# Moving the operand splits, the out-projection pieces and the first weight tiles of a fused attention and MLP kernel

### What is the reference?

```
def reference(x, wq, wk, wv, wo, gate_w, up_w, down_w, gate_scale, up_scale, down_scale):
    # x: (4, 512, 512); wq (2048, 512), wk and wv (512, 512), wo (512, 2048)
    xn = _layernorm(x, axis=-1)
    # attention: 16 query heads, 4 key/value heads of 128, rope on q and k,
    # then a causal linear attention whose scores decay by exp(-lam * distance)
    s = _L0_attn_ref(xn, wq, wk, wv, wo)
    # MLP with weights rounded to float8_e4m3fn, inner width 1536
    #   gate = silu((xn @ q(gate_w)) * gate_scale); up = (xn @ q(up_w)) * up_scale
    #   ffn  = ((gate * up) @ q(down_w)) * down_scale
    g = _silu(_L0_ffn_ref(xn, gate_w, up_w, down_w, gate_scale, up_scale, down_scale))
    return x + s * g
```

### Which lines change?

Three things are moved, and no arithmetic is dropped. (1) In the first projections of the attention, the splits of f (`fuse_hi` on ScalarE, `fuse_rest` on GpSimd) are put one or two places earlier. (2) In a step, out-projection pieces 0, 1 and 2 are put behind query projections 3, 4 and 5, VectorE collects them inside its own loop over the query tiles (`after`), and piece 3 stands between the state and the scores; piece 2 uses bank 1 instead of 4. The score blocks are reordered, so that those of heads 0 and 1 come first, and each score block waits for its own heads alone. (3) For the first batch the gate and up products of two weight tiles, instead of one, are done ahead of the transposes of the second batch; the pieces of those two tiles are loaded and rounded first.

```diff
--- before.py
+++ after.py
@@ -24,13 +24,13 @@
-BLOCKS = [(3, 0, HG, 3, 1), (2, 0, 2, 2, 2), (2, 2, 2, 2, 2), (0, 0, HG, 1, 1), (1, 0, HG, 1, 1), (0, 0, HG, 0, 1)]
+BLOCKS = [(2, 0, 2, 2, 2), (2, 2, 2, 2, 2), (3, 0, HG, 3, 1), (0, 0, HG, 1, 1), (1, 0, HG, 1, 1), (0, 0, HG, 0, 1)]
 NBL = len(BLOCKS)
...
           (slice(0, HG), slice(P, 2 * P)), (slice(0, HG), slice(0, P))]
-ODONE = [1, 2, 4, 5]
-OF_BLOCK = [None, 0, 1, 2, 2, 3]
+ODONE = [2, 2, 4, 5]
+OF_BLOCK = [0, 1, None, 2, 2, 3]
 NOT = len(OTILES)
@@ -53,9 +53,9 @@
 GU = 2 * KT * P
-PIECES = [(m, c * KT * P, (c + 1) * KT * P) for m in range(SLABS) for c in range(PARTS)] + [(m, 0, WHOLE) for m in range(SLABS, MT)]
+PIECES = [(m, c * KT * P, (c + 1) * KT * P) for m, c in ((0, 0), (0, 1), (1, 0), (1, 1), (0, 2), (1, 2))] + [(m, 0, WHOLE) for m in range(SLABS, MT)]
 NPIECES = len(PIECES)
-UNITS = [(s, m) for m in range(MT) for s in (0, 1)] + [(s, m) for s in (2, 3) for m in range(MT)]
+UNITS = [(s, m) for s in (0, 1) for m in range(SLABS)] + [(s, m) for m in range(SLABS, MT) for s in (0, 1)] + [(s, m) for s in (2, 3) for m in range(MT)]
 NU = len(UNITS)
@@ -142,7 +142,7 @@
         proj_ps = [bank[4], bank[5], bank[0], bank[1], bank[2], bank[4]]
-        out_ps = [bank[5], bank[0], bank[4], bank[5]]
+        out_ps = [bank[5], bank[0], bank[1], bank[5]]
         st_ps = bank[3]
@@ -208,7 +208,9 @@
         def ready(m, down=False):
-            return PARTS * m + PARTS if m < SLABS else PARTS * SLABS + 2 * (m - SLABS) + (2 if down else 1)
+            if m < SLABS:
+                return 2 * SLABS + m + 1 if down else 2 * m + 2
+            return PARTS * SLABS + 2 * (m - SLABS) + (2 if down else 1)
         def run_steps(eng, step):
             def group(g, final):
@@ -258,13 +260,13 @@
             sp.dma_start(ident[:], ident_in).then_inc(ident_sem, 16)
-            load_piece(0)
-            load_piece(1)
+            for q in range(2 * SLABS):
+                load_piece(q)
+            sp.dma_start(scale_sb[:], scales).then_inc(const_in, 16)
             for i in range(TT, 2 * TT):
                 load_x(i)
-            sp.dma_start(scale_sb[:], scales).then_inc(const_in, 16)
             sp.dma_start(k_decay[:], k_decay_tab).then_inc(k_decay_in, 16)
-            for q in range(2, SLABS * PARTS):
+            for q in range(2 * SLABS, SLABS * PARTS):
                 load_piece(q)
@@ -409,19 +411,24 @@
                 norm_hi(i)
+            w_floor(2)
+            w_floor(3)
             act.wait_ge(const_in, 16)
             silu_gate(0, 0)
-            w_floor(2)
+            silu_gate(0, 1)
             fuse_hi(0)
...
                 norm_hi(i)
-            for q in range(PARTS, 2 * PARTS):
-                w_floor(q)
+            w_floor(4)
+            fuse_hi(1)
+            w_floor(5)
             silu_gate(1, 0)
-            w_floor(2 * PARTS)
-            for m in range(1, MT):
+            w_floor(6)
+            silu_gate(1, 1)
+            w_floor(7)
+            for m in range(SLABS, MT):
                 silu_gate(0, m)
@@ -572,10 +579,11 @@
             fuse_hi(first + 2)
-            projections(0, {1: [lambda: fuse_hi(first + 3)], "k": [lambda: fuse_hi(first + 4)],
-                            3: [lambda: fuse_hi(first + 5), lambda: fuse_hi(first + 6)],
-                            4: [lambda: fuse_hi(first + 7), lambda: fuse_hi(first + 8)],
-                            QK: [lambda: fuse_hi(first + 9), lambda: fuse_hi(first + 10), lambda: fuse_hi(first + 11)],
+            projections(0, {1: [lambda: fuse_hi(first + 3), lambda: fuse_hi(first + 4)],
+                            "k": [lambda: fuse_hi(first + 5)], 2: [lambda: fuse_hi(first + 6)],
+                            3: [lambda: fuse_hi(first + 7), lambda: fuse_hi(first + 8)],
+                            4: [lambda: fuse_hi(first + 9), lambda: fuse_hi(first + 10)],
+                            QK: [lambda: fuse_hi(first + 11)],
                             "state": [lambda: gates(NB - 1)]})
@@ -634,7 +642,7 @@
                 if m >= 1:
-                    dve.wait_ge(w_ready, q - PARTS + 1 if m < SLABS else ready(m - 1, down=True))
+                    dve.wait_ge(w_ready, (q if c0 >= GU else q - 1) if m < SLABS else ready(m - 1, down=True))
                 dve.tensor_scalar(mag[:, c0:c1].bitcast(I32), wst[:, m % WRING, c0:c1].bitcast(I32),
@@ -684,26 +692,31 @@
             w_round(1)
+            w_exponent(2)
+            w_exponent(3)
             for i in range(TT):
...
             mean_var(2)
-            w_exponent(2)
+            w_round(2)
+            w_round(3)
+            inv_std(2)
             dve.wait_ge(const_in, 16)
             fuse(0, 0)
-            inv_std(2)
-            w_round(2)
-            for q in range(PARTS, 2 * PARTS):
-                w_exponent(q)
+            w_exponent(4)
+            fuse(0, 1)
             for i in range(TT, 2 * TT):
                 norm_lo(i)
-            w_round(PARTS)
-            w_round(PARTS + 1)
+            w_round(4)
+            w_exponent(5)
             fuse(1, 0)
-            w_round(PARTS + 2)
-            w_exponent(2 * PARTS)
-            for m in range(1, MT):
+            w_round(5)
+            w_exponent(6)
+            fuse(1, 1)
+            w_round(6)
+            w_exponent(7)
+            for m in range(SLABS, MT):
                 if m + 1 < MT:
@@ -795,7 +808,7 @@
-            def projections(n, g, tables=None, beside={}):
+            def projections(n, g, tables=None, beside={}, after={}):
@@ -815,6 +828,8 @@
                         q_decay_head(n, r - 2)
+                    for other in after.get(r, ()):
+                        other()
                 qk_rest(n, QK - 1)
@@ -877,6 +892,11 @@
             def step(n, g, b, start=False, edge=False, final=False, last=False):
+                def collect(u):
+                    accumulate(n, g, b, u)
+                    if final and u < KT - 1:
+                        finish(n, b, u)
+
                 for t in range(HEAD, NBL):
@@ -900,20 +920,16 @@
                         beside = {r: [lambda h=h: ow_split_lo(g, h) for h in hs] for r, hs in ((0, (0, 1, 2)), (1, (3,)))}
-                    projections(n + 1, g + 1 if edge else g, g + 1 if edge else None, beside)
+                    after = {r: [lambda u=r - 2: collect(u)] for r in (2, 3, 4)}
+                    projections(n + 1, g + 1 if edge else g, g + 1 if edge else None, beside, after)
                 if last:
...
                     return
-                for u in range(KT):
-                    if u == 2:
-                        st_rest(n + 1)
-                    if u == KT - 1:
-                        for t in range(HEAD):
-                            decay_block(n + 1, t)
-                    accumulate(n, g, b, u)
-                    if final and u < KT - 1:
-                        finish(n, b, u)
+                st_rest(n + 1)
+                for t in range(HEAD):
+                    decay_block(n + 1, t)
+                collect(KT - 1)
@@ -991,11 +1007,11 @@
             fuse_rest(first + 1)
-            fuse_rest(first + 2)
-            projections(0, {1: [lambda: fuse_rest(first + 3), lambda: fuse_rest(first + 4)],
-                            "v": [lambda: fuse_rest(first + 5), lambda: fuse_rest(first + 6)],
-                            4: [lambda: fuse_rest(first + 7), lambda: fuse_rest(first + 8)],
-                            VD + QK: [lambda: fuse_rest(first + 9), lambda: fuse_rest(first + 10), lambda: fuse_rest(first + 11)]})
+            projections(0, {1: [lambda: fuse_rest(first + 2), lambda: fuse_rest(first + 3), lambda: fuse_rest(first + 4)],
+                            2: [lambda: fuse_rest(first + 5), lambda: fuse_rest(first + 6)],
+                            "v": [lambda: fuse_rest(first + 7), lambda: fuse_rest(first + 8)],
+                            4: [lambda: fuse_rest(first + 9), lambda: fuse_rest(first + 10)],
+                            VD + QK: [lambda: fuse_rest(first + 11)]})
             for t in range(HEAD):
@@ -1033,7 +1049,7 @@
                     if s == 0:
-                        pe.wait_ge(w_ready, PARTS * m + side + 1 if m < SLABS else ready(m))
+                        pe.wait_ge(w_ready, 2 * m + side + 1 if m < SLABS else ready(m))
                     elif m == 0:
@@ -1068,10 +1084,13 @@
                         last.then_inc(gu_done, 1)
+            for m in range(1, SLABS):
+                gate_up(UNIT[0, m])
             for i in range(TT, 2 * TT):
                 ln_transpose(i)
-            gate_up(UNIT[1, 0])
-            for m in range(1, MT):
+            for m in range(SLABS):
+                gate_up(UNIT[1, m])
+            for m in range(SLABS, MT):
                 gate_up(UNIT[0, m])
@@ -1107,8 +1126,10 @@
                     pe.wait_ge(rot_d, (tile + 1) // 2 - 1)
-                elif tile < 2:
-                    pe.wait_ge(acc_d, (n - 1) * KT + 3 + tile)
+                elif tile == 0:
```

(46 more changed lines are left out.)

### Where does the old version spend its time?

One profiled execution on the slowest core, in us unless ns is written; L12 is line 12 of the kernel. 1 busy time (PEld: TensorE's weight loads), 2 busy tenths in 40 slices (PEclk: granted clock), 3 DMA queues, 4 the chain that ended last, 5 costly groups with the idle time before them and its releaser, 6 DMA issues.

```text
span 988.6 us, 12631 instructions
## 1 busy us (share of the span) xinstructions
PE 919.1 (93%) x4192; PEld 758.2 (77%) x4192; DVE 628.4 (64%) x875; ACT 426.8 (43%) x725; POOL 415.1 (42%) x299
## 2 busy tenths in 40 slices
PE   4899999999986899999999999999999999898986
PEld 3688888888865778787787877878778787686866
DVE  7877632112233384867968668778684786869686
ACT  3445333223242454454554544646345364443521
POOL 2011132222244554645546555464554655535451
PEclk9999999999998899999999999999999999999999
DMA  5833030410110340202312112223020240443324
GB/s 184 309 113 111 11 129 1 170 43 1 68 61 0 128 149 1 85 23 106 129 56 94 43 43 85 82 89 121 27 85 0 85 156 13 162 116 111 102 54 139
DMA packets 20057, 86.10 MB, mean 87 GB/s; under 512 B 2480, under 2 KB 3632, under 8 KB 16560
## 3 DMA queue, kind: packets, MB, share of 16 engines
q1 hardware_dynamic: 20016, 85.56, 25.0%
HBM read 68.78 MB, written 16.78 MB: 87 GB/s over the span
## 4 chain that ended last, share of the span: by engine, by line
PE 36%; issue 30%; POOL 20%; DVE 10%; ACT 2%; DMA 1%; SPq 0%; POOLq 0%; DVEq 0%; ACTq 0%
PE bank L1009 35%; POOL d_r L962 12%; POOL rot L971 8%; DVE d_sb L785 1%; DVE rot L760 1%; DVE q_r L766 1%; DVE rot L759 1%; DVE acc L845 1%; DMA rot<-mlp_gate 1%; ACT q_r L462 1%; PE bank L1019 1%; DVE d_sb L831 0%; DMA stage<-in_x_nat 0%; DVE d_sb L776 0%; DVE acc L843 0%
## 5 line engine op out<-in xcount | busy, mean ns | idle before, releaser
L1009 PE MATMUL bank<-xn,aw 128*128 128x512 f32 x1152 | 273.2, 393 | 0.5 <-DVE aw L667 0.5
L962 POOL TENSOR_TENSOR d_r<-d_sb,d_r 128x512 fp32r<-128x512 f32 x160 | 218.8, 1381 | 117.8 <-ACT d_r L507 115.8
L1009 PEld LDWEIGHTS bank<-xn,aw 128*128 128x128 f32 x1152 | 215.8, 189 | 46.5 <-issue 1.4
L971 POOL TENSOR_TENSOR rot<-rot 128x512 f32<-128x512 f32 x80 | 129.4, 1617 | 210.1 <-DVE rot L760 210.1
L1009 PE MATMUL bank<-xn,gu_w 128*128 128x512 f32 x768 | 183.0, 394 | 4.0 <-DVE fz L662 1.7
L1009 PE MATMUL bank<-o_r,ow 128*128 128x512 f32 (+1 forms) x816 | 182.6, 377 | 0.0
L1009 PEld LDWEIGHTS bank<-xn,gu_w 128*128 128x128 f32 x768 | 145.6, 190 | 35.9 <-DVE dn_w L654 2.1
L507 ACT CAST d_r<-d_sb 128x512 fp32r<-128x512 f32 x160 | 97.1, 619 | 166.1 <-DVE d_sb L831 136.1
L1009 PEld LDWEIGHTS bank<-o_r,ow 128*128 128x128 f32 x816 | 145.9, 188 | 27.3
L759 DVE TENSOR_TENSOR rot<-bank,rope 128x512 f32<-128x512 f32 x80 | 54.8, 684 | 95.7 <-ACT rot L475 95.5
L1009 PE MATMUL bank<-fsplit,dn_w 128*128 128x512 f32 x384 | 100.5, 408 | 11.7 <-POOL fsplit L943 11.7
(11 more groups left out here) (69 smaller groups left out, 857.2 us busy)
## 6 DMA issues: line engine op xcount, KB each, us to landing
xn<-xn_split SPq DMA_DIRECT2D x15, 2048.0 KB, 7.8
xn_split<-xn SPq DMA_DIRECT2D x4, 2048.0 KB, 8.9
wst<-in_mlp_w SPq DMA_DIRECT2D x10, 768.0 KB, 4.5
stage<-in_attn_w SPq DMA_DIRECT2D x4, 1536.0 KB, 6.5
stage<-in_x_nat SPq DMA_DIRECT2D x16, 256.0 KB, 4.7
mlp_gate<-gout SPq DMA_DIRECT2D x16, 256.0 KB, 2.9
stage<-in_out_w SPq DMA_DIRECT2D x4, 1024.0 KB, 4.8
stage<-in_x_t SPq DMA_DIRECT2D x15, 256.0 KB, 5.2
```

The lines of the kernel that those rows point to most:

```text
L962: pool.tensor_tensor(d_r[:, e % SRING, 1, :], d_sb[:, e % SRING, :], d_r[:, e % SRING, 0, :].bitcast(F32), ALU.subtract).then_inc(d_lo, 1)
L971: pool.tensor_tensor(rot1[:, r % RRING, :], rot1[:, r % RRING, :], rot2[:, r % RRING, :], ALU.add).then_inc(qk_sum, 1)
L1009: last = pe.matmul(dst, a, b, start=start and x == 0, stop=stop and x == len(pairs) - 1)
```

### How fast was the old version?

| | before |
|---|---|
| time, median of 3 runs | 993.4 us |
| the profiled execution: its time, its span | 990.39 us, 988.6 us |
| TensorE matmul busy | 919.1 us (93%) |
| VectorE busy | 628.4 us (64%) |
| ScalarE busy | 426.8 us (43%) |
| GpSimd busy | 415.1 us (42%) |
| mean granted TensorE clock | 0.983 |
| chain that ended last | PE 36%, issue 30%, POOL 20%, DVE 10% |

### Faster or slower?

Change in run time: -3.0%.

The changed kernel takes 964.1 us (median of 4 runs, 962.6 to 964.2) against 993.8 us before: a ratio of 0.9699, 95% interval 0.9678 to 0.972, so 29.7 us less.

What follows compares the result with a forecast made beforehand. The prediction took TensorE, busy for 93% of the span, to bound the kernel. Splits of f 17 us, steps 21 us and start 2 us summed to 40 us, so 953 us, 8 times in 10 between 943 and 970 us.

Steps and rivals of the forecast that it cites:

- the sum of 40 us: Whole kernel: the forecast gain, 17 us for splits of f, 21 us for the steps and 2 us for the start.
- Only TensorE's waits and slow stretches can be won: Whole kernel: TensorE is busy for 93% of the span, so only its waits and slow stretches can be won.
- 8 us for the clock: TensorE's slow stretches: 5 us back around the splits of f and 3 us in the attention steps.
- Splits of f, forecast 17 us: Before the attention: splits one place earlier lie under a projection; all 11.7 us of waits and 5 us of clock won.
- The estimate of 5 us for the clock: Behind the split gaps: 2.7 us from the last 24 products, with two shorter stretches of the same kind 5 us back.
- Steps, forecast 21 us: The 15 attention steps: out-projections between query tiles let VectorE catch up; 18 of 29.5 us of waits, 3 us of clock.
- the 18 us of the forecast: Attention steps: the part of the 29.5 us of waits for VectorE's accumulation that was counted as won.
- the 3 us of clock: Attention steps: gain from products running at a higher clock, counted beside 18 us of waits.
- the cover that the decayed blocks (scores times their decay) lost: Attention steps: decayed blocks lose the out-projection that hid their splits; a reason to count only 18 of 29.5 us.
- Start, forecast 2 us of gain: Start of the MLP: the second weight tile fills the 2.4 us wait but postpones ScalarE's normalisation; 2 us counted.
- The way to a slower kernel: Query loop: VectorE, in order, waits for out-projection pieces; 3 us lost in each of 15 steps, about 998 us; slower 0.05.

### Why was the prediction right, and where it missed?

The change made the kernel 29.7 us faster (993.8 to 964.1 us), because TensorE, which bounds it, no longer waits in two places: for the lower splits of f ahead of the attention (11.7 us of waits before, 0.3 us after), and for VectorE's accumulation in the attention's steps (29.5 us before, none after, against 10.4 us of new waits for a query split). The splits of f moved one place earlier are worth 18.1 us (putting them back alone gave 982.2 us), the new order of the 16 attention steps 16.1 us (980.2 us), and the new start takes 4.5 us back (without it 959.6 us). The forecast was 953 us, faster, with a range of 943 to 970 us. Direction and range held; the sum of 40 us was a third too large.

1. **Only TensorE's waits and slow stretches can be won: right.** TensorE did the same 4192 products; its idle time fell from 70 to 45 us. Its busy time fell by 3.2 us, where the forecast took 8 us for the clock: some 6 us came from the stretch before the attention, and the start lost 3.5 us.

2. **Splits of f, forecast 17 us: right, 18.1 us.** ScalarE and GpSimd reached the splits only behind the rotation of a query tile, and TensorE waited 3.9 us three times. One place earlier they run under a projection. The estimate of 5 us for the clock was the useful part. With only these splits put back, the stretch from the first projection to the first state product went from 43.8 to 61.3 us, 17.5 us for 11.7 us of waits, and 24 products behind the last wait took 8.61 us again, where 24 in a row take 5.60 us in the changed kernel. The clock's share is thus some 6 us, against 5 in the estimate. The Trainium skill ("TensorE: Matmul & The Clock Gate", "Part 1: The HAM clock gate") says that TensorE runs throttled at 1.2 GHz unless its own recent activity keeps it at 2.4 GHz. The run agrees, since the slow products go with the gaps: the mean granted clock of the kernel is 0.980 with the gaps and 0.988 without.

3. **Steps, forecast 21 us (18 of waits, 3 of clock): the mechanism right in the middle steps, wrong in the last head group; 16.1 us.** With only the old order of the steps put back the kernel took 980.2 us. From the first state product to the end TensorE idled 36.5 us there and 19.8 us in the changed kernel: 16.8 us, near the 18 us of the forecast. It was busy 620.5 and 619.9 us: of the 3 us of clock only 0.6 us came. In the eleven middle steps the time fell by 14.0 us, 1.27 us a step, with 1.46 us of wait a step to win. What is missing there is the cover that the decayed blocks (scores times their decay) lost, as forecast: GpSimd's splits of them now come last before TensorE, but with waits of 0.2 us at most. The last group had three waits of 3.95 us (11.9 us) with products at the lower clock behind them, and gained some 3 us; so the slow products stayed too. The step that failed is how the finishing operations of this group (an output piece times its gate, then the sum with x) were priced: the forecast saw that they would stand ahead of the last query split, but gave them no price of their own, and did not see that one of them waits, in order, for a store. Output pieces 0 and 2 share a buffer; piece 2 is now ready so soon after piece 0 that VectorE stands still for its store, for 2.57 us in one step and 2.31 us in the next, the query split behind it is late, and TensorE waits 4.25 and 4.15 us. In the third step of this kind VectorE waits for no store, and TensorE still waits 1.97 us. With a third buffer, and nothing moved on VectorE, the three waits fell from 10.4 to 5.6 us and the kernel took 957.6 us; with the finishing of piece 2 behind the decayed blocks they fell to 1.5 us and it took 958.0 us. Either gives back some 6 us, more than the 4.9 us by which the steps fell short. Which part of the new order (the places of the out-projection pieces, the order of the blocks, the bank of piece 2) gives how much of the 16.1 us is open.

4. **Start, forecast 2 us of gain: wrong in sign, a loss of 4.5 us.** The step that failed is the reading of the wait of 2.4 us as the thing that the second weight tile fills. It did fill it (0.2 us is left), and the forecast named the price, that the normalisation of the second batch moves back, but took only 0.4 us off for it. It did not follow what comes next: the third weight tile has to be rounded by VectorE, and VectorE got there later. The second batch's first products started at 31.9 instead of 28.4 us, and VectorE, in order, waited 2.80 us for TensorE and 2.30 us for ScalarE before it rounded the third tile. TensorE waited 5.57 us for that tile, where before it waited 1.7 us at that place. Before and behind this wait the clock was low (0.81 and 0.62 granted): two groups of 32 products took 9.2 us each instead of 7.4, 3.5 us together. Rounding the third tile ahead of those two waits cut the wait to 3.18 us and brought the first projection product 3.1 us forward; the kernel took 960.4 us, by intervals not clear of the changed kernel. What sets the remaining 3.2 us is open, and so is what of the 3.5 us of slow products belongs to which wait.

5. **The way to a slower kernel, VectorE held up by out-projection pieces inside its query loop: not seen in the middle.** The middle steps have waits of 0.2 us or less. VectorE was held up in the last group, by the finishing operations and the store and not by waits for the pieces.

The miss of 10.3 us is the start (forecast +2, measured -4.5: 6.5 us) and the steps (4.9 us), less the 1.1 us by which the splits did better. These differences of medians carry some 2 us either way.

### What carries over to other kernels?

When work is moved to fill a wait, follow the engine that releases the next wait, not only the one that idles. On an engine that works in order, list every wait of the operations that now stand ahead of a critical one, stores of a two-buffer ring among them, with their durations: here two such waits, of 2.57 and 2.31 us, cost some 6 us, about a third of what the new order gained. And count a gap on TensorE with the slow products behind it: 11.7 us of waits were worth 17.5 us.

### What did the runs show of the hardware?

- The same gap is followed now by the full clock and now by a lower one. The stretch from the state product of step 0 to that of step 1 took 36.7 us in the changed kernel at a granted clock of 1.00, and 37.9 us at 0.96 with the third output buffer, though the work there is the same and the wait in front of it too (2.9 us). Of the six kernels with the new order of steps two took 36.7 to 36.8 us and four 37.8 to 37.9 us. A difference of 1.2 us at one such place in single traces therefore proves nothing.
- VectorE's product of a query tile with its decay (128x256) took 1.51 us with GpSimd working on a sum of two SBUF tensors beside it, and 0.42 us with GpSimd idle (timeline of the changed kernel, last group):

```profile
879.55 1.67 POOL L987 TENSOR_TENSOR rot<-rot 128x512 f32<-128x512 f32 x1 [3.71 <-DVE rot L773]
879.99 1.51 DVE L798 TENSOR_TENSOR d_sb<-rot,q_decay 128x256 f32<-128x256 f32 x1
...
886.71 0.42 DVE L798 TENSOR_TENSOR d_sb<-rot,q_decay 128x256 f32<-128x256 f32 x1
```

  The Trainium skill ("SBUF — State Buffer", "SBUF: two separate sides") says that VectorE and GpSimd share one pair of ports, held by one of them for a whole instruction, and that a VectorE operation with two SBUF inputs needs it. The trace agrees: the operation ends at 881.50 us, 0.28 us after GpSimd's sum (881.22 us), though it alone takes 0.42 us and was started at 879.99 us.
